# An early bias in four matmuls instead of eight, and the adjacency's first quarter loaded as the second transfer

**Profiler page.** How to read it: one execution, slowest core, us unless ns; L and a number is a source line. 1 busy time by engine, 2 the same in 40 slices (tenths; PEclk the granted TensorE clock), 3 DMA queues, 4 the chain that set the end, 5 groups by cost and what they waited for, 6 DMA issues and landing times.

```text
span 149.8 us, 2537 instructions; the slowest of 8 cores (147.7 to 149.8 us)
## 1 busy us (share of the span) xinstructions
PE 141.9 (95%) x662; PEld 118.2 (79%) x662; DVE 107.7 (72%) x226; ACT 76.5 (51%) x140; POOL 25.2 (17%) x41
## 2 busy tenths in 40 slices
PE   4879999999999999999999999999999999999980
PEld 4657788888887888888888888888888888888980
DVE  0868788979778797794957959269493595463893
ACT  4354531675679453573445834449344393134640
POOL 1417224438400005000130002300013000000000
PEclk9999999999999999999999999999999999999998
DMA  3999200720400002111031100311003111030004
GB/s 110 197 275 336 66 0 4 106 37 0 66 4 7 0 0 79 53 53 31 11 88 49 48 23 4 86 55 45 26 0 88 39 51 37 0 140 4 2 0 140
DMA packets 8848, 8.83 MB, mean 59 GB/s; under 512 B 2049, under 2 KB 6146, under 8 KB 8834
## 3 DMA queue, kind: packets, MB, share of 16 engines
q1 hardware_dynamic: 7888, 7.35, 17.3%
q0 software_dynamic: 944, 1.31, 4.9%
q10 hardware_dynamic: 2, 0.00, 0.0%
HBM read 4.46 MB, written 1.05 MB: 37 GB/s over the span
## 4 chain that ended last, share of the span: by engine, by line
PE 90%; DMA 5%; issue 1%; ACT 1%; DVE 1%; SPq 1%; DVEq 0%; ACTq 0%
PE ps_a L332 26%; PE ps_z L343 8%; PE ps_z L342 8%; PE ps_z L341 8%; PE ps_v L341 7%; PE ps_v L343 7%; PE ps_v L342 7%; DMA staging<-adj_t 5%; PE ps_r L332 4%; PE ps_r L342 4%; PE ps_r L343 4%; PE ps_r L341 4%; PE ps_v L356 2%; PE ps_z L356 2%; PE ps_r L489 1%
## 5 line engine op out<-in xcount | busy, mean ns | idle before, releaser
L312 POOL DMA_DIRECT2D staging<-staging x16 | 7.9, 506 | 66.7 <-DVE staging L785 66.7
L579 ACT ACTIVATE a_hi<-ps_a 128x512 fp32r<-128x512 f32 x14 | 8.3, 596 | 19.9 <-PE ps_a L332 19.9
L332 PE MATMUL ps_a<-adj_hi,nat_hi 128*128 128x512 f32 x56 | 16.3, 403 | 0.0
L749 DVE TENSOR_TENSOR a_lo<-ps_a,a_hi 128x512 fp32r<-128x512 f32 x14 | 9.6, 690 | 9.2 <-ACT a_hi L579 9.2
L332 PE MATMUL ps_a<-adj_hi,nat_lo 128*128 128x512 f32 x56 | 15.7, 398 | 0.0
L332 PE MATMUL ps_a<-adj_lo,nat_hi 128*128 128x512 f32 x56 | 15.5, 393 | 0.0
L811 DVE TENSOR_TENSOR r<-ps_r,hu 128x512 f32<-128x512 f32 x12 | 8.2, 692 | 9.0 <-PE ps_r L343 9.0
L613 ACT ACTIVATE r<-r,gate_bias 128x512 f32<-128x512 f32 x12 | 8.3, 722 | 11.2 <-DVE r L811 11.2
L835 DVE TENSOR_TENSOR v<-v,z 128x512 f32<-128x512 f32 x10 | 6.9, 694 | 8.3 <-ACT v L641 8.2
L332 PEld LDWEIGHTS ps_a<-adj_hi,nat_lo 128*128 128x128 f32 x56 | 10.8, 193 | 2.3
L332 PEld LDWEIGHTS ps_a<-adj_hi,nat_hi 128*128 128x128 f32 x56 | 10.6, 193 | 2.4 <-issue 0.3
(11 more groups left out here) (120 smaller groups left out, 338.2 us busy)
## 6 DMA issues: line engine op xcount, KB each, us to landing
staging<-staging SPq DMA_DIRECT2D x48, 32.0 KB, 1.9
xs<-x SPq DMA_DIRECT2D x4, 256.0 KB, 5.4
staging<-adj_t SPq DMA_DIRECT2D x4, 256.0 KB, 7.4
outs<-xs SPq DMA_DIRECT2D x32, 32.0 KB, 1.9
w_sum<-gate_weights SPq DMA_DIRECT2D x3, 256.0 KB, 8.5
w_sum<-gate_weights POOLq DMA_DIRECT2D x3, 256.0 KB, 3.9
w_sum<-u_weights SPq DMA_DIRECT2D x2, 256.0 KB, 8.4
staging<-staging POOLq DMA_DIRECT2D x16, 32.0 KB, 1.8
```

Of the source, the lines that this page charges most:

```text
L312: pool.dma_start(landed_square(e, (e + 2) % G), state_square(e, (e + 2) % G)).then_inc(opposite_moved[c], 16)
L332: return pe.matmul(mix_bank[q][j][:], rows[s][:, k, tile(j)], columns[:, k, :], start=start, stop=stop, skip_group_check=True)
L579: act.activation(to, sums, ACT.Copy).then_inc(a_hi_ready, 1)
L749: dve.tensor_tensor(to, sums, high.bitcast(F32), ALU.subtract).then_inc(a_lo_ready, 1)
```

**Starting point.**

| | us |
|---|---|
| time, median of 3 runs | 150.49 (150.15 to 152.79) |
| the profiled execution's own time | 151.35 |
| its span on the slowest core (core 2) | 149.8 |
| spans of the other cores | 147.7 to 148.8 |
| TensorE busy, on core 2 | 141.9 (95%) |
| VectorE busy | 107.7 (72%) |
| ScalarE busy | 76.5 (51%) |
| GpSimd busy | 25.2 (17%) |

**Reference program.**

```python
# x: (16, 512, 256), adj: (512, 512), all float32
h = relu(layernorm(x))
x = x + (einsum('nm,bmd->bnd', adj, h) @ weight + bias)      # first layer
h = relu(layernorm(x))
for _ in range(3):                                           # gated layer, h0 = h
    a = einsum('nm,bmd->bnd', adj, h); av = concat([a, a])
    z = sigmoid(av @ w3.T + w3_b + h @ u3.T + u3_b)
    r = sigmoid(av @ w4.T + w4_b + h @ u3.T + u3_b)
    hv = tanh(av @ w5.T + w5_b + (r * h) @ u5.T + u5_b)
    h = (1 - z) * h + z * hv
return x + h
```

**Change tried.** The bias is now read into two partitions, 0 and 32, by two small transfers. VectorE puts its high part into partition 0 and its rest into partition 32 of one tile that is otherwise zero. A stationary matrix with ones in rows 0 and 32 then adds both in one matmul for each bank, so four matmuls stand where eight stood. The operations of ScalarE and GpSimd for the bias go to VectorE, ahead of its first statistics. Eight transposes are added behind the bias matmuls, the wait ahead of the bridging transposes is for the rest of the adjacency's first quarter and not for its landing, and the bridging transposes are four where they were six. The first quarter's load goes ahead of the load of row 0's second half. ScalarE takes the first quarter ahead of the first half's high parts, and the second quarter ahead of the second half's. VectorE takes the first quarter's rest and the first half's rests ahead of the second half's statistics.

```diff
@@ -87,10 +87,10 @@
         rh_hi = sb("rh_hi", [P, J, N], F32R)
         rh_lo = sb("rh_lo", [P, J, N], F32R)
         ident = sb("ident", [P, P])
-        first_row = sb("first_row", [P, P], F32R)
-        bias_row = sb("bias_row", [P, D])
-        bias_hi = sb("bias_hi", [P, D], F32R)
-        bias_lo = sb("bias_lo", [P, D], F32R)
+        two_rows = sb("two_rows", [P, P], F32R)
+        bias_row = sb("bias_row", [2 * SQUARE, D])
+        bias_high = sb("bias_high", [2 * SQUARE, D], F32R)
+        bias_parts = sb("bias_parts", [P, D], F32R)
         minus_half = sb("minus_half", [P, HALF])
         bias_raw = sb("bias_raw", [P, 2, 3, J])
         gate_bias = sb("gate_bias", [P, 3, J])
...
@@ -203,8 +203,9 @@
                 sp.dma_start(adj_raw[:, k, :], adj_t[k]).then_inc(adj_loaded[k], 16)
 
             load_x(0, 0)
+            load_adj(0)
             load_x(0, 1)
-            for k in range(T):
+            for k in range(1, T):
                 load_adj(k)
             load_x(1, 0)
             sp.dma_start(w_sum[:, W0], l0_weight).then_inc(w_loaded[W0], 16)
@@ -274,9 +275,6 @@
                 pool.wait_ge(w_loaded[w], 16)
                 pool.dma_start(w_sum[:, w], gate_weights[g, 1], accum_op=ALU.add).then_inc(w_sum_ready[w], 16)
 
-            pool.wait_ge(bias_hi_ready, 1)
-            pool.tensor_tensor(bias_lo[:], bias_row[:], bias_hi[:].bitcast(F32),
-                               ALU.subtract).then_inc(bias_lo_ready, 1)
             pool.wait_ge(consts_ready, 1)
             inverse_std(0, 0)
             inverse_std(0, 1)
@@ -468,23 +466,21 @@
                         for j in range(J):
                             weighted(last_bank[i][j], U5, j, rh_hi, rh_lo, False, True, piece(i)).then_inc(v_done, 1)
 
-            WARM_TURNS, BRIDGING_TURNS = 8, 6
+            WARM_TURNS, BRIDGING_TURNS = 8, 4
             pe.wait_ge(ident_ready, 1)
             for _ in range(WARM_TURNS):
                 pe.transpose(ps_r[0][:, 0:P], ident[:], ident[:])
 
-            def bias_part(s, b, part, start):
-                return pe.matmul(proj_bank[s][b][:].rearrange("p (t d) -> p t d", d=D), first_row[:],
-                                 part[:].unsqueeze(1).to_broadcast([P, HALF, D]), start=start, stop=False,
-                                 skip_group_check=True)
-
-            pe.wait_ge(first_row_ready, 1)
-            for part, ready in ((bias_hi, bias_hi_ready), (bias_lo, bias_lo_ready)):
-                pe.wait_ge(ready, 1)
-                for s in range(ROWS):
-                    for b in range(J):
-                        bias_part(s, b, part, part is bias_hi)
-            pe.wait_ge(adj_loaded[0], 16)
+            pe.wait_ge(two_rows_ready, 1)
+            pe.wait_ge(bias_parts_ready, 2)
+            for s in range(ROWS):
+                for b in range(J):
+                    pe.matmul(proj_bank[s][b][:].rearrange("p (t d) -> p t d", d=D), two_rows[:],
+                              bias_parts[:].unsqueeze(1).to_broadcast([P, HALF, D]), start=True, stop=False,
+                              skip_group_check=True)
+            for _ in range(WARM_TURNS):
+                pe.transpose(ps_r[0][:, 0:P], ident[:], ident[:])
+            pe.wait_ge(adj_lo_ready[0], 1)
             for _ in range(BRIDGING_TURNS):
                 pe.transpose(ps_r[0][:, 0:P], ident[:], ident[:])
 
@@ -651,17 +647,14 @@
                         act.wait_ge(h_new, J * c + j + 1)
                         act.activation(h_hi[s][:, j, :], h[s][:, j, :], ACT.Copy).then_inc(h_hi_ready, 1)
 
-            act.wait_ge(bias_cleared, 1)
-            act.dma_start(bias_row[0:1, :], l0_bias.partition_broadcast(1)).then_inc(bias_row_loaded, 16)
+            for row in (0, SQUARE):
+                act.dma_start(bias_row[row:row + 1, :], l0_bias.partition_broadcast(1)).then_inc(bias_row_loaded, 16)
             act.wait_ge(ident_ready, 1)
             act.activation(table_probe[:], ident[:, 0:1], ACT.Sigmoid)
-            act.activation(first_row[:], ident[:, 0:1].to_broadcast([P, P]), ACT.Copy).then_inc(first_row_ready, 1)
-            act.wait_ge(bias_row_loaded, 16)
-            act.activation(bias_hi[:], bias_row[:], ACT.Copy).then_inc(bias_hi_ready, 1)
+            split_adj(0)
             norm_first(0, 0)
-            split_adj(0)
+            split_adj(1)
             norm_first(0, 1)
-            split_adj(1)
             split_adj(2)
             split_adj(3)
             split_weight(W0)
@@ -870,19 +863,31 @@
                     last_sum(1, 0)
                     last_sum(1, 1)
 
-            dve.memset(bias_row[:], 0.0).then_inc(bias_cleared, 1)
+            dve.memset(bias_parts[:].bitcast(F32), 0.0).then_inc(bias_cleared, 1)
+            dve.wait_ge(ident_ready, 1)
+            dve.tensor_tensor(two_rows[:], ident[:, 0:1].to_broadcast([P, P]),
+                              ident[:, SQUARE:SQUARE + 1].to_broadcast([P, P]), ALU.add).then_inc(two_rows_ready, 1)
+            low = slice(SQUARE, SQUARE + 1)
+            dve.wait_ge(bias_row_loaded, 32)
+            dve.tensor_copy(bias_high[low, :], bias_row[low, :]).then_inc(bias_high_ready, 1)
+            dve.wait_ge(bias_cleared, 1)
+            dve.tensor_copy(bias_parts[0:1, :], bias_row[0:1, :]).then_inc(bias_parts_ready, 1)
+            dve.wait_ge(bias_high_ready, 1)
+            dve.tensor_tensor(bias_parts[low, :], bias_row[low, :], bias_high[low, :].bitcast(F32),
+                              ALU.subtract).then_inc(bias_parts_ready, 1)
             for b in range(J):
                 norm_stats(0, b)
                 norm_var(0, b)
                 norm_eps(0, b)
                 center(0, b * HALF)
                 center(0, b * HALF + 1)
-            center_rest(0, 0)
-            center_rest(0, 1)
-            adj_rest(0)
+                if b == 0:
+                    adj_rest(0)
+                    center_rest(0, 0)
+                    center_rest(0, 1)
+            adj_rest(1)
             center_rest(0, 2)
             center_rest(0, 3)
-            adj_rest(1)
             adj_rest(3)
             norm_stats(1, 0)
             norm_var(1, 0)
```

More of the change, by code:

```diff
@@ L124, in adjacency_blocks_kernel @@
             sem(f"{k}_ready") for k in ("stats", "var", "vareps", "rstd", "shift", "xn", "x2"))
-        bias_cleared, first_row_ready, bias_hi_ready, bias_lo_ready = (
-            sem(k) for k in ("bias_cleared", "first_row_ready", "bias_hi_ready", "bias_lo_ready"))
+        bias_cleared, two_rows_ready, bias_high_ready, bias_parts_ready = (
+            sem(k) for k in ("bias_cleared", "two_rows_ready", "bias_high_ready", "bias_parts_ready"))
         adj_done, proj_done, turned = sem("adj_done"), sem("proj_done"), sem("turned")
```

**Effect.** Change in run time: +0.67%.

| | before | after |
|---|---|---|
| time, median of 22 runs each | 150.44 us | 151.34 us |
| fastest of the 22 | 149.70 | 151.14 |
| span of the slowest core in the profile | 149.8 (core 2) | 149.7 (core 7) |
| spans of the other cores | 147.7 to 148.8 | 148.8 to 149.7 |
| first product starts, median of 8 cores | 9.04 | 9.43 |

The ratio of the times is 1.0067, 95% interval 1.0053 to 1.0081: slower by 0.7%, within 2%.

The account below looks back on a forecast made before the run. TensorE, 95% busy, was taken to set the end. Undisturbed cores losing about 0.3 us and the late one gaining about 1.5 were to nearly cancel in the median: 150.2 us, range 148.8 to 151.6.

Parts of the forecast that it names:

- Where the change acts: Whole kernel: the change counts only by when the first adjacency product starts and how fast its other operands arrive.
- When the product starts: First product on an undisturbed core: start at 8.2 to 9.0 us, four bias matmuls saving about 1.7, mostly taken back.
- The bias operations on VectorE: VectorE ahead of the first statistics: three small bias operations make these 0.5 to 0.8 us late.
- The end of the product: First product, undisturbed core: second half's high part at about 10.6 us, k=2's operands at 12.1, end near 15.0 against 14.6.
- The slowest core against the others: Up to the first product's end: late core gains about 1.5 us, undisturbed cores lose about 0.3, nearly cancelling in the median.
- The strongest rival, half pace inside the product: First product: gaps inside it drop TensorE to half pace, time 152.3 us; slower by over 2% was given 0.03.

**Why the prediction was wrong.**

**The main cause.** The kernel became 0.9 us slower in the median because VectorE hands over the operands of the first product's second half later, and because TensorE starts that product later. The product ends 1.33 us later (14.80 to 16.13 us, median of the cores), and behind it the kernel takes 0.2 us more. Its end is now tied to VectorE's last operand, the rest (value minus high part) of the adjacency's fourth quarter, which comes 2.0 us later (12.66 to 14.68). On all eight cores the product ends 1.45 us after that rest; before it was 1.8 to 3.3 us.

The 2.0 us have two parts. Three bias operations stand ahead of the first statistics, 1.08 us on core 0, and moved their median start from 4.24 to 5.07. And in the new order VectorE waits 1.50 us for ScalarE where it waited 0.22. Two runs show that this path decides. With ScalarE taking the third and fourth quarters before it waits for the second half, and GpSimd kept off while VectorE does its last rest, that rest took 0.68 us instead of 1.36, the stretch from the first statistics to the product's end fell from 11.06 to 10.4 us, and the slowest of cores 4 to 7 took 149.5 us against 149.3 for the kernel before. The same kernel without the wait of GpSimd had 11.3 us in that stretch on seven of eight cores, and 150.2 us against 148.9.

But the rest isn't the whole loss. TensorE lost about 0.36 us in waiting for it. Had the rest been in time, the product would have ended at about 15.8 us, by my estimate from these rows, as TensorE was itself late by then. With VectorE's order alone undone (on another chip) no core waited for the rest, and the product still ended at 15.51, with the kernel at 1.0036 (1.0014 to 1.0059) of the time before.

**Where the change acts: right.** The prediction said that the change counts only by the start of the first product and by how fast its operands come. From the product's end on, the typical core takes 133.19 us before and 133.38 after.

**When the product starts: 0.4 to 1.2 us too early.** It was to start at 8.2 to 9.0 us and started at 9.43, later than the 9.04 of before. Four bias matmuls fewer save 1.7 us, as the prediction had it. But they start 0.6 us later (5.18 against 4.56), since three dependent operations on VectorE prepare their operand where one on ScalarE did. Eight more transposes took 1.7 us, and four bridging turns took 0.71 us on core 0 where six had taken 0.73 on core 3. Nothing is left of the saving.

**The bias operations on VectorE: slightly under.** The first statistics were to come 0.5 to 0.8 us later and came 0.84 later in the median. The three operations take 1.08 us though each handles one partition of 256 elements: 0.28, 0.28 and 0.41 us, and the steps between them.

**The end of the product: the step that failed.** The prediction put the second half's high part at 10.6 us, let TensorE find the third quarter's operands at 12.1, and had the product over at 15.0. That high part came at 11.26: the bias operations took a little more, and VectorE's wait of 0.49 us for ScalarE's first high part, ahead of the first half's rests, had no term. So the third quarter's first matmul came at 12.9. TensorE would not have been there at 12.1 either: with its late start and slow first matmuls it would have come at about 12.7 in the median without that wait, an estimate from the same rows. The 0.8 us between 12.1 and 12.9 are most of the 1.13 us by which the end was missed. The other part, 0.36 us, is the wait for the fourth quarter's rest, which was left out of the sum. That rest stands last in VectorE's order, so it inherits every delay ahead of it. The forecast for the typical core was a loss of 0.3 us, and it lost 1.33. That the time still fell inside the range of 148.8 to 151.6 us is owed to the width of the range and not to the sum.

**The slowest core against the others: half right.** The late core of the profile before did lose its excess: it had waited to 9.09 us for the first quarter, and then its first four matmuls ran at half pace (0.43 to 0.58 us apart; the prediction said twelve). After, the eight cores end the product within 0.5 us of each other, and 22 runs lie within 0.42 us (151.14 to 151.56). But the gain on a late core could cancel the typical core's loss only if that loss was 0.3 us. The fastest runs went from 149.70 to 151.14, by 1.44 us. The medians differ by 0.90, so the steadier start gave back about 0.5, an estimate that takes the fastest runs for ones without a late core.

**The strongest rival, half pace inside the product: not behind the gaps, but at the start.** Behind the two gaps one matmul starts 0.3 us after the one before and the next ones 0.23, so the gaps didn't slow TensorE. But on seven of eight cores after, the product's first one to four matmuls started 0.33 to 0.58 us apart, which cost those cores 0.3 to 0.8 us. The prediction tied this pace to the wait for the first quarter. Before, cores 6 and 7 had it too, with no wait on TensorE from the first bias matmul on, so the wait isn't needed for it; what sets it stays open. On cores 3 and 4 after, this slow start and not an operand made the third quarter late.

**What the single parts show.** With the new load order and engine orders alone the ratio was 1.0048 (1.0018 to 1.0078), with the four bias matmuls alone 1.0029 (0.9998 to 1.0060), with the whole change 1.0067 (1.0053 to 1.0081). The orders cost, and the second interval holds 1. The bias arithmetic by itself isn't cleanly sized: moved to ScalarE and GpSimd it gave 1.0020 (0.9997 to 1.0043), but it then delayed the product's start to 9.86 us, and the product still ended at 16.05. With the first quarter loaded as the second transfer and nothing else changed, the median of cores 4 to 7 took 149.1 us against 148.1 and the slowest of them 149.2 against 148.9; by which path isn't shown. It isn't a fixed cost: the kernel that came to 149.5 against 149.3 has the same load order.

**What to carry to other kernels.**

When an engine's order is changed so that the first operand comes sooner, follow that engine to the last operand of the same product: here the early first operand gained nothing, as TensorE came to it later than before, and the last one, which inherits every wait ahead of it, then set the end. When one operand binds, look also at when the engine that waits would have been done without it: here only 0.36 us sooner. Halving the matmuls of a step saved nothing here, as their operand was prepared by more dependent operations on an engine that had work waiting; look for the engine that sits idle at that time (ScalarE waited 2.3 us for the inverse deviation). And compare the fastest runs as well as the medians when one core is often late: a change can steady the late core and slow all others.

**What the runs showed of the hardware that was not expected.**

Where VectorE's and GpSimd's subtractions overlap, one of them stretches, and it is the one that began later. The same subtraction of 128x512 elements took 0.68 us on VectorE alone, or where GpSimd's began 0.44 us behind it. It took 1.36 in the change, where GpSimd's rest of the third quarter had begun 0.48 us earlier (12.96), and 1.78 when GpSimd's weight rest had begun 0.35 us earlier. In both it ended 0.55 us after GpSimd's. The stretch isn't new: before, it was 1.48. GpSimd can be the one that waits: with VectorE's order undone its rest of the third quarter took 2.53 us, against 1.3 to 1.5 elsewhere. It began while VectorE was in the rests of the second half, with two more rests right behind them:

```profile
10.57 0.88 DVE L712 SCALAR_TENSOR_TENSOR nat_lo<-xn,rstd,nat_hi 128x256 fp32r<-128x256 f32 x2
...
11.28 2.53 POOL L270 TENSOR_TENSOR adj_lo<-staging,adj_hi 128x512 fp32r<-128x512 f32 x1 [1.72 <-ACT adj_hi L547]
...
11.37 1.29 DVE L679 TENSOR_TENSOR adj_lo<-staging,adj_hi 128x512 fp32r<-128x512 f32 x2
```

The Trainium skill, page "SBUF — State Buffer", section "Who interferes with whom", says that a VectorE instruction with two SBUF inputs contends with a GpSimd instruction that reads SBUF, and that whichever came first decides who waits. These rows agree: 1.36 and 1.78 us for VectorE with GpSimd first, and 2.53 us for GpSimd with VectorE first.

The granted clock doesn't show every slow stretch of TensorE. On the slowest core before it reads 1.00, which is the 2.4 GHz level, from 10.40 to 12.20 us, while matmuls of 512 columns started at 10.39, 10.97, 11.40, 11.83 and 12.25, which is 0.43 to 0.58 us apart, and also 1.00 from 12.80 to 15.00, where they started 0.23 us apart. TensorE had idled for 1.06 us ahead of 9.23. The columns are the stretch, its length, the busy time of PE, PEld, DVE, ACT and POOL with the number of instructions that touch the stretch, the granted clock, the DMA share and GB/s:

```profile
10.40:12.20 1.80, 1.80 (x6) 1.47 (x5) 1.60 (x4) 1.76 (x4) 0.41 (x1) 1.00 0.93 290
12.80:15.00 2.20, 2.20 (x11) 1.81 (x10) 1.97 (x6) 0.41 (x1) 1.82 (x2) 1.00 1.01 353
```
